# A recurrence in six staggered streams over step-major Wx, accumulated onto a bank that VectorE filled

**Profile.** How to read it: one execution, slowest core, us unless ns; L and a number is a source line. 1 busy time by engine, 2 the same in 40 slices (tenths; PEclk the granted TensorE clock), 3 DMA queues, 4 the chain that set the end, 5 groups by cost and what they waited for, 6 DMA issues and landing times.

```text
span 1357.0 us, 21710 instructions
## 1 busy us (share of the span) xinstructions
PE 1256.5 (93%) x6288; PEld 1148.3 (85%) x6288; DVE 1023.1 (75%) x1465; ACT 806.0 (59%) x1521; POOL 611.4 (45%) x551
## 2 busy tenths in 40 slices
PE   5999999999999999999999999999996999999800
PEld 5999999999999999999999999999995766555400
DVE  5587877777777877787777777777778988977780
ACT  3556566665555555556556665555553998888600
POOL 3545554555454445445554554454552003640264
PEclk9999999999999999999999999999998999999955
DMA  8444444444444544454545454545334912990069
GB/s 136 69 72 73 73 82 72 73 77 76 71 73 79 85 80 80 76 118 76 119 78 119 75 125 73 118 77 125 65 83 103 374 52 82 365 403 3 0 239 377
DMA packets 365387, 155.97 MB, mean 115 GB/s; under 512 B 354688, under 2 KB 355616, under 8 KB 362528
## 3 DMA queue, kind: packets, MB, share of 16 engines
q1 hardware_dynamic: 364224, 154.97, 48.4%
q10 hardware_dynamic: 1120, 0.50, 0.2%
HBM read 78.35 MB, written 77.07 MB: 115 GB/s over the span
## 4 chain that ended last, share of the span: by engine, by line
PE 90%; issue 4%; POOL 3%; DVE 1%; DMA 1%; ACT 1%; POOLq 0%; SPq 0%; DVEq 0%; ACTq 0%
PE bank L485 62%; PE bank L555 16%; POOL wxB L763 2%; PE bank L508 2%; PE bank L518 2%; PE bank L519 2%; PE bank L509 2%; PE bank L523 2%; PE bank L525 2%; PE bank L524 2%; DMA work<-x 1%; POOL operands L727 0%; POOL extra L755 0%; DVE extra L918 0%; POOLq L87 0%
## 5 line engine op out<-in xcount | busy, mean ns | idle before, releaser
L485 PE MATMUL bank<-operands 128*128 128x392 f32 (+2 forms) x4608 | 891.5, 347 | 1.4 <-POOL operands L712 1.4
L485 PEld LDWEIGHTS bank<-operands 128*128 128x128 f32 x4608 | 842.5, 188 | 8.6 <-issue 1.9
L912 DVE RECIPROCAL extra<-extra 128x392 f32<-128x392 f32 x128 | 332.4, 2597 | 189.6 <-ACT extra L659 189.5
L727 POOL TENSOR_TENSOR operands<-extra,operands 128x392 fp32r<-128x392 f32 x128 | 138.9, 1085 | 303.9 <-ACT operands L642 303.9
L631 ACT ACTIVATE work<-bank,extra 64x56 f32<-64x56 f32 (+2 forms) x192 | 110.7, 577 | 163.3 <-PE bank L485 162.8
L642 ACT ACTIVATE extra<-bank 128x392 f32<-128x392 f32 x128 | 63.8, 499 | 205.2 <-PE bank L519 205.2
L727 POOL TENSOR_TENSOR operands<-work,operands 128x392 fp32r<-128x392 f32 x128 | 132.2, 1033 | 110.9 <-DVE operands L889 110.9
L719 POOL TENSOR_TENSOR operands<-work,operands 128x392 fp32r<-128x392 f32 (+1 forms) x128 | 126.4, 988 | 94.7 <-ACT operands L631 93.0
L712 POOL TENSOR_TENSOR operands<-work,operands 128x392 fp32r<-128x392 f32 x128 | 120.5, 963 | 12.2 <-ACT operands L615 12.2
L884 DVE SCALAR_TENSOR_TENSOR work<-extra,work 128x392 f32<-128x392 f32 x128 | 111.2, 869 | 13.3 <-DVE extra L877 10.7
L936 DVE SCALAR_TENSOR_TENSOR bank<-wxA,extra,bank 128x196 f32<-128x196 f32 (+1 forms) x194 | 104.3, 579 | 15.0 <-PE bank L555 6.7
(11 more groups left out here) (94 smaller groups left out, 1364.9 us busy)
## 6 DMA issues: line engine op xcount, KB each, us to landing
work<-x SPq DMA_DIRECT2D x64, 392.0 KB, 6.3
t_scratch<-work SPq DMA_DIRECT2D x256, 98.0 KB, 2.4
wx_scratch<-work SPq DMA_DIRECT2D x256, 98.0 KB, 2.4
extra<-t_scratch SPq DMA_DIRECT2D x20, 784.0 KB, 8.1
wxA<-wx_scratch SPq DMA_DIRECT2D x8, 1568.0 KB, 7.1
wxB<-wx_scratch SPq DMA_DIRECT2D x8, 1568.0 KB, 19.0
out<-wxA SPq DMA_DIRECT2D x16, 784.0 KB, 6.0
out<-wxB SPq DMA_DIRECT2D x16, 784.0 KB, 9.1
```

The costliest lines, as they stand in the source:

```text
L485: mm = pe.matmul(o[:, a - first:b - first, :], wk[:, n_conv, half, blk, dx, :], src[:, rows, dx:dx + W], start=(n == 0), stop=(n == last))
L727: pool.tensor_tensor(lo[:, n, :], whole[:, n, :], f32(hi[:, n, :]), ALU.subtract).then_inc(signal, 1)
L912: dve.reciprocal(rs_t[:, k % 2, :], sd_t[:, k % 2, :]).then_inc(rs_done, 1)
```

**Old kernel.**

| | before |
|---|---|
| time, median of three runs | 1354.01 us |
| the profiled execution: its own time | 1358.8 us |
| its span in the profile | 1357.0 us |
| busy PE / DVE / ACT / POOL in the span | 93% / 75% / 59% / 45% |
| first product of the recurrence (L555) | 1052.5 us |
| its last sigmoid ends | 1280.8 us |
| VectorE's projection product of a chunk (L896) | 558 ns |
| VectorE's statistics of a chunk (L902) | 567 ns |
| granted TensorE clock, mean | 0.967 |

**Task.**

```python
Wx = einsum('bti,hi->bth', tokens, W)
Wx = (flat - mean) * rsqrt(var + BN_EPS) * gamma + beta      # mean, var over B*T
def step(yt, wx_t):
    yt = sigmoid(wx_t + yt @ V.T)
    return yt, yt
_, ys = scan(step, y0, swapaxes(Wx, 0, 1))                   # 3136 steps
out = t + ys                                                 # back to NCHW
```

**Patch.** The scan has segments of 28 tokens in all slots and six streams of 2, 2, 3, 3, 3 and 3 slots, 112 columns a slot. `turns_of_streams` gives the one order in which all engines take them: streams 0 and 1 in every round and 2 in every second one, for 38 rounds; then two streams at a time, one halfway through and one new, in three phases of 19 rounds; then the last alone for 19. Wx is kept step by step, so that one step of all segments of a slot is 112 words side by side. VectorE writes each chunk's projection in that order into a buffer of a whole image, and the image is stored at once. VectorE fills a bank with scale*Wx+bias, up to two steps ahead of the stream, and TensorE's product accumulates onto it; each of four stream places has two banks. Eight products write the banks once beforehand. GpSimd adds the states, read at a stride, to t, which is loaded to the place of a slot before (to the staging buffer for slots 0 and 2), from the end of stream 0 on; the sums are stored slot by slot. The loops of the recurrence are unrolled, and the serial scan is fitted to the new layout.

```diff
 HKV = 2
 STOK = H * W
 SLOTS_ALL = B // 2
-SLOTS_W = SLOTS_ALL // 2
-SEG = [16, 28]
-SEGS = [STOK // n for n in SEG]
-GROUPS = [[(n, 1) for n in range(6)],
-          [(n, 2) for n in range(6, SLOTS_ALL, 2)]]
-STREAMS = max(len(g) for g in GROUPS)
-FIRST_SLOTS = sum(n for _, n in GROUPS[0])
+SLOTS_A = 7
+SLOTS_B = SLOTS_ALL - SLOTS_A
+SEG = 28
+PARTS = 2 * W // SEG
+SEGS = PAIRS * PARTS
 WARM = 10
-STEPS = [WARM + n for n in SEG]
-STATES = [1, 1 + STEPS[0], 1 + STEPS[0] + STEPS[1]]
-WARM_UNROLL, STEP_UNROLL = 5, 4
-PE_UNROLL = 3
+STEPS = WARM + SEG
+STREAMS = [(0, 2), (2, 2), (4, 3), (7, 3), (10, 3), (13, 3)]
+PHASES = [((0, 1), (0, 1, 2), 38), ((2, 3), (2, 3), 19), ((3, 4), (3, 4), 19), ((4, 5), (4, 5), 19), ((5,), (5,), 19)]
...
+def turns_of_streams():
+
+    taken = [0] * len(STREAMS)
+    for even, odd, rounds in PHASES:
+        for k in range(rounds):
+            for s in (odd if k % 2 else even):
+                yield s, taken[s]
+                taken[s] += 1
+    assert taken == [STEPS] * len(STREAMS), taken
+
+
...
-        wxA = ctx.enter_context(nc.sbuf_tensor("wxA", [P, SLOTS_W * STOK], F32))
...
         ones = cut_e(1)
         flag = cut_e(1)[0:1, :].bitcast(I32)
...
+        def states_of(slot, n=1):
+
+            return slots_of(slot, n).rearrange("p (a l k) -> p a l k", a=n, l=SEG)
+
+        def in_time(slot, h):
+
+            return slots_of(slot).rearrange("p (l m i) -> p i m l", l=SEG, m=PARTS)[:, h * PAIRS // 2:(h + 1) * PAIRS // 2]
+
+        def first_states(slot, n, shift):
+
+            return before[:, slot:slot + n, shift:shift + SEGS].rearrange("p a (i m) -> p a m i", m=PARTS)
+
+        def bank_of(s, n):
+
+            return ps[s % 4 * 2 + n % 2][:, 0:STREAMS[s][1] * SEGS]
+
+        def t_place(slot):
+
+            return stage.rearrange("p a n -> p (a n)") if slot in (0, 2) else slots_of(max(slot - 2, 0))
...
+            def store_wx(it, j):
+
+                n, slot, half = j % 2, it * (UNROLL // 2) + j // 2, j % 2
+                for par in range(2):
+                    to = wx_dram[slot, halves[half], :, par * PARTS // 2:(par + 1) * PARTS // 2, :]
+                    sp.dma_start(to.rearrange("c l m i -> c l (m i)"),
+                                 wx_t[halves[par], n, :].rearrange("p (l k) -> p l k", l=SEG)).then_inc(wx_out[n], 16)
...
+
+            def load_t(slot):
+
+                for h in range(2):
+                    sp.dma_start(t_place(slot)[:, h * UNIT:(h + 1) * UNIT],
+                                 pair_of(t_flat, slot)[:, h * UNIT:(h + 1) * UNIT]).then_inc(t_in[slot % 2][h], 16)
 
             load_t(0)
-            load_t(1)
-            for k in range(FIRST_UNITS):
-                sp.wait_ge(o_pool, k + 1)
-                store_out(STAGED_UNITS[k], o_slot[k // 2])
-                load_t(k + 2)
-                if k % 2 and k > 1:
-                    load_ahead(k // 2 - 1)
-            load_ahead(FIRST_SLOTS - 1)
-
-
-            by_pool, by_dve = FIRST_UNITS, 0
-            for k in range(UNITS - FIRST_UNITS):
-                if by_pool - FIRST_UNITS < (k + 1) * (len(STAGED_UNITS) - FIRST_UNITS) // (UNITS - FIRST_UNITS):
-                    sp.wait_ge(o_pool, by_pool + 1)
-                    store_out(STAGED_UNITS[by_pool], o_out)
-                    if by_pool + 2 < len(STAGED_UNITS):
-                        load_t(by_pool + 2)
-                    by_pool += 1
-                else:
-                    sp.wait_ge(o_dve, by_dve + 1)
-                    store_out(AHEAD_UNITS[by_dve], o_out)
-                    by_dve += 1
-            for n in range(FIRST_SLOTS):
-                sp.wait_ge(o_slot[n], 32)
-            sp.wait_ge(o_out, 16 * (UNITS - FIRST_UNITS))
+            for slot in range(SLOTS_ALL):
+                for h in range(2):
+                    sp.wait_ge(added, 2 * slot + h + 1)
+                    sp.dma_start(pair_of(out_flat, slot)[:, h * UNIT:(h + 1) * UNIT],
+                                 t_place(slot)[:, h * UNIT:(h + 1) * UNIT]).then_inc(stored[slot % 2], 16)
+                if slot == 0:
+                    sp.wait_ge(checked, 1)
+                    load_t(1)
+                    sp.wait_ge(stored[0], 32)
+                if slot + 2 < SLOTS_ALL:
+                    load_t(slot + 2)
+            for k in range(2):
...
-            def step(grp, s, stream, n, y_prev):
-
-                pe.wait_ge(y_ready[s], n)
-                pe.matmul(sums(grp, s, stream), vt_bd, y_prev, start=True, stop=True).then_inc(vy_ready[s], 1)
-
             pe.wait_ge(s_vt, 16)
+            pe.wait_ge(wxA_in, 16 * SLOTS_A)
+            pe.wait_ge(s_done, CHUNKS)
+            pe.wait_ge(sq_h, CHUNKS)
             pe.wait_ge(sd_done, CHUNKS)
-            for grp, streams in enumerate(GROUPS):
-                base = STATES[grp]
-                with pe.Fori(0, WARM // WARM_UNROLL) as it:
-                    for k in range(WARM_UNROLL):
-                        for s, stream in enumerate(streams):
-                            step(grp, s, stream, it * WARM_UNROLL + (base + k), first_states(grp, stream, 1, 1))
-                for s, stream in enumerate(streams):
-                    step(grp, s, stream, base + WARM, first_states(grp, stream))
-                with pe.Fori(0, (SEG[grp] - 1) // PE_UNROLL) as it:
-                    for k in range(PE_UNROLL):
-                        for s, stream in enumerate(streams):
-                            step(grp, s, stream, it * PE_UNROLL + (base + WARM + 1 + k),
-                                 segments(grp, stream)[:, :, :, it * PE_UNROLL + k])
-
-            pe.wait_ge(verdict_done, 7)
+            pe.wait_ge(wx_done, CHUNKS)
+            pe.wait_ge(f_dve, 2)
+            for bank in ps:
+                mm = pe.matmul(bank[:, 0:3 * SEGS], vt_bd, wxA[:, 0:3 * SEGS], start=True, stop=True)
+            mm.then_inc(primed, 1)
+
+            def step(s, n):
+                slot, count = STREAMS[s]
+                if n < WARM:
+                    y_prev = first_states(slot, count, 1)
+                elif n == WARM:
+                    y_prev = first_states(slot, count, 0)
+                else:
+                    y_prev = states_of(slot, count)[:, :, n - WARM - 1, :]
+                shape = "p (a k) -> p a k" if n > WARM else "p (a m i) -> p a m i"
+                dims = dict(a=count) if n > WARM else dict(a=count, m=PARTS)
+                need(pe, y_ready[s], n)
+                pe.wait_ge(seeded[s], n + 1)
+                pe.matmul(bank_of(s, n).rearrange(shape, **dims), vt_bd, y_prev, start=False, stop=True,
+                          skip_group_check=True).then_inc(vy_ready[s], 1)
+
+            for s, n in turns_of_streams():
+                step(s, n)
...
-            def step(grp, s, stream, n, dst):
-                act.wait_ge(pre_ready[s], n)
-                act.activation(dst, sums(grp, s, stream), ACT.Sigmoid, bias=wx_s[:, 9:10]).then_inc(y_ready[s], 1)
-
-            act.wait_ge(w_ready, 1)
-            for grp, streams in enumerate(GROUPS):
-                base = STATES[grp]
-                with act.Fori(0, WARM // WARM_UNROLL) as it:
-                    for k in range(WARM_UNROLL):
-                        for s, stream in enumerate(streams):
-                            step(grp, s, stream, it * WARM_UNROLL + (base + k), first_states(grp, stream, 1, 1))
-                with act.Fori(0, SEG[grp] // STEP_UNROLL) as it:
-                    for k in range(STEP_UNROLL):
-                        for s, stream in enumerate(streams):
-                            step(grp, s, stream, it * STEP_UNROLL + (base + WARM + k),
-                                 segments(grp, stream)[:, :, :, it * STEP_UNROLL + k])
+            def step(s, n):
+                slot, count = STREAMS[s]
+                act.wait_ge(vy_ready[s], n + 1)
+                if n < WARM:
+                    dst = first_states(slot, count, 1)
+                    src = bank_of(s, n).rearrange("p (a m i) -> p a m i", a=count, m=PARTS)
+                else:
+                    dst = states_of(slot, count)[:, :, n - WARM, :]
+                    src = bank_of(s, n).rearrange("p (a k) -> p a k", a=count)
+                act.activation(dst, src, ACT.Sigmoid).then_inc(y_ready[s], 1)
+
+            for s, n in turns_of_streams():
+                step(s, n)
...
+            def compare(s):
+
+                slot, count = STREAMS[s]
+                for k in range(slot, slot + count):
+                    assumed = first_states(k, 1, 1)[:, 0]
+                    pool.wait_ge(y_ready[s], STEPS)
+                    i = pool.tensor_tensor(assumed, assumed, states_of(k)[:, 0, SEG - 1, :].rearrange(
+                        "p (m i) -> p m i", m=PARTS), ALU.subtract)
+                i.then_inc(checked, 1)
+
+            for s, (first, count) in enumerate(STREAMS):
+                compare(s)
+                for slot in range(first, first + count):
+                    for h in range(2):
```

(129 more changed lines are left out.)

80 lines of the change are left out of this document (31 added, 49 removed).

**Effect.** The edit saved 3.4% of the run time.

The changed kernel takes 1309.42 us, the median of four runs (1300.70 to 1310.58), against 1353.26 us for the kernel before (four runs): a ratio of 0.9661 with a 95% interval of 0.9618 to 0.9705, so 44 us or 3.4% faster. The forecast was 1264 us in a range of 1225 to 1315: the right side and inside the range, but half of the forecast gain did not come. The profiled execution took 1310.07 us with a span of 1308.2 us.

The account below looks back on a forecast made before the run. PE was taken to bound the conv and projection stage, the chain or PE the recurrence's rounds, with GpSimd possibly binding instead. 1354 - 305 (recurrence and tail before) + 210 (after) + 5 (PE gaps) = 1264 us, range 1225 to 1315.

Parts of the forecast that it names:

- one stream's chain (product, sigmoid, product) or TensorE's work binds a round: Recurrence: a round of two streams takes 1.45 to 1.7 us, whichever of the two binds.
- the size of the rounds: Recurrence: 19 rounds of two small products at 1.25 us plus 95 at 1.52, about 168 us.
- two handovers between engines: Recurrence, within each round: two handovers cost 0.3 us together, beside product and sigmoid.
- The tail: Behind the streams: only stream 5's six half slots, 3.5 us each or more, with last store and flag 25 to 32 us.
- its total of 210 us: Recurrence and what follows it: the 305 us that hang on the change become 210.
- its sum for GpSimd: Output adds: 32 of about 4.6 us, 147 us after stream 0 ends roughly 52 us in, end at about 205 us.
- their sum of 305: Kernel before: recurrence from 1052 to about 1281 us plus 76 us of adding and storing, 305 us.
- Priming the banks: Before the recurrence's rounds: priming adds 4 us to their about 168 us.
- gaps of TensorE: Conv and projection stage: 5 us allowed for PE gaps, with DVE going to 87%.
- The way to a slower kernel: First stage: DVE's strided operations outrun the chunk, 2 us over in half of 128 chunks, 1390 us; slower has chance 0.06.

**Why the prediction was right in its side and wrong in its size.**

**What made the kernel faster.** The main cause is that the adding and storing of the output moved beside the recurrence: behind the last sigmoid the kernel before needed 73.0 us, the changed one 36.3 us, 37 of the 49 us between the two profiled spans (44 us between the medians). Before, 20 of the 32 adds of t stood there, now six. In the kernel before GpSimd waited there for a load of t between its adds, 2.2 to 4.3 us before each of the last four, with the DMA engines busy for 0.82 of the time from 1300 us on. With GpSimd's adds held back until all streams were done, and nothing else altered, the changed kernel took 1424.5 instead of 1309.4 us and 157.5 us behind the streams, slower than the kernel before, in which twelve adds ran beside streams already. The streams themselves were hardly slowed by the adds: they took 172.3 us up to the last phase with them and 171.9 us without.

**What the recurrence gave.** It went from 231.5 to 207.9 us, while the first stage and the priming of the banks took 11.5 us more. Filling the bank ahead, so that VectorE is out of the way from state to state, is needed for that with only two or three streams in flight: with VectorE put back between product and sigmoid the recurrence lasted 282.3 us and the kernel 1384 us. The forecast left open whether one stream's chain (product, sigmoid, product) or TensorE's work binds a round, that is one step of each of two streams, and put it at 1.45 to 1.7 us; with side-by-side states and at full clock it was 1.37 us, with two streams as with one, so the chain binds. States read side by side help to keep it short: before, a product of 224 columns read at a stride took 0.99 us from its start to its end, at one every 0.81 us, and now one of 336 columns takes 0.85.

**The step that failed: the size of the rounds, 168 us forecast and 207.9 measured.** The forecast priced nearly all products and sigmoids by rows whose states lie side by side. Ten of each stream's 38 steps keep their states four words apart, and the step at the handover reads them so too. These strided rows were in no term of its sum. There the product of 336 columns takes 1.44 us in the chain instead of 0.85 and the sigmoid 0.78 instead of 0.46, a round 2.29 instead of 1.37 us; and since a new stream warms up beside an older one, its slow rounds are the older one's rounds as well. With the warm-up states laid side by side up to the last of these steps, the recurrence took 168.2 us and the kernel 1271.0 us, 38 us less. That is the miss in its amount, and that it then comes to the forecast 168 us is luck. With the states side by side the 38 rounds up to the end of stream 0 took 47 us (53 by the forecast's prices), the 57 rounds of two streams 84 (87), and the last 19, most of them at half clock, 37 (29). A round had been priced at 1.52 us against 1.37, with two handovers between engines at 0.3 us against 0.06, and the fall of the clock had been left out.

**The clock.** In the last phase one stream is alone; TensorE was busy 3.21 us of 5 at a granted clock of 1.00 (2.4 GHz), in rounds with 0.83 us of products and 0.54 us idle, and then the clock fell to 0.50 (1.2 GHz) and each product went from 0.85 to 1.50 us. With the gap of each round filled by a product that nothing reads it stayed at 1.00, the last phase took 26 instead of 36 us, and the kernel 1300.9 us, 9 less. When the clock falls varies: in the run with the adds held back it fell some 10 us later into the phase, after twelve rounds instead of four.

**The tail.** The forecast's words put it at 25 to 32 us, but its total of 210 us for priming, recurrence and tail leaves 38 behind 4 and 168; neither that way (197 to 204 us) nor its sum for GpSimd (about 205) gives 210 as it stands. It took 36.3: six adds in 28.0 us, and 7 us for the last store and the end. An add with one operand read at a stride took 4.28 us (forecast 4.6, the plain one had 3.5). That GpSimd might bind was named and did not happen in the changed kernel, where it sat idle for 9.9 us before the last stream ended; with the warm-up states side by side it worked from stream 0's end with a single wait of 6 us, began the last comparison 1.3 us behind the last sigmoid, and just about did. The forecast also read the recurrence before as ending at 1281 us, with 76 us behind it; it ended at 1284.0, with 73.0, which leaves their sum of 305 as it was.

**The start.** Priming the banks took 7.2 us for the 4 forecast, at a granted clock of 0.68 (0.50 in the 6 us before), and the first stage's end came 3.6 us later, where 5 us had been allowed for gaps of TensorE; 2.0 of them were there when the last convolution products began.

**The way to a slower kernel did not come about.** The forecast's was that VectorE's projection product and statistics, now at a stride, would no longer fit into the time of a chunk, and the kernel would end at 1390 us. VectorE's projection product and statistics of a chunk went from 558 and 567 to 916 ns each, 0.7 us a chunk together (0.9 forecast, though ScalarE's 219 ns more for 224 words, which it took as its measure, give 0.77 for two operations of 392). VectorE went from 76% to 86% busy, and TensorE, which binds that stage, stayed busy without a gap from 100 to 900 us with 4388 records against 4391.

**What to carry to other kernels.**

When few streams are in flight, price a round by the slowest stream in it, form by form: look up for every step of it, the warm-up and the handover too, how far apart its operands lie. A layout that serves one shift at the end (here the handover) need hold only in the step that makes it. Work on an idle engine moved beside a chain-bound stage cost next to nothing here (0.4 us of 172), until that engine's own sum reaches the end, which a row of its cost times its count tells beforehand (32 adds of 4.28 us are 137 us).

**What was not expected of the hardware.**

VectorE's `tensor_tensor` of two SBUF operands (128x1776) behind the last comparison took 6.05 us in the changed kernel, in the one whose gaps in the last phase are filled by products, and in the one with VectorE put back between product and sigmoid, but 27.17 us both in the kernel with the warm-up states side by side and in the one with the adds held back. In all five it began 0.09 us or less after the first of GpSimd's last six adds (4.25 us each). In the changed kernel it got in after that add, and GpSimd's second and third add took 6.03 and 5.11 us; in the two with 27.17 us GpSimd's six adds took 25.4 us without a loss, and VectorE was done only 1.9 us behind the last. With the warm-up states side by side this operation stood in the chain that ended last, 9.2 us from GpSimd's last add to the end of the kernel instead of 6.9. What decides who gets in stays open. The kernel before shows the other side, in its timeline:

```profile
1298.42 13.69 DVE L958 TENSOR_TENSOR wxB<-wxB,wxA 128x1568 f32<-128x1568 f32 x8
...
1303.99 18.74 POOL L763 TENSOR_TENSOR wxB<-wxB,extra 128x1568 f32<-128x1568 f32 x2 [10.55 <-DMA extra<-t_scratch]
...
1315.87 2.58 DVE L969 TENSOR_REDUCE extra<-extra 128x1 f32<-128x1170 f32 x2
```

Of these two adds of GpSimd, 3.48 us in the median, one took 15.30 us, from 1303.99 us on: 3.4 us more than up to the start of VectorE's reductions at 1315.87 us, before which its two-operand rows and `tensor_scalar` ran without a gap. The Trainium skill ("SBUF — State Buffer", section "Who interferes with whom") says that a VectorE instruction with two SBUF inputs contends with a GpSimd instruction that reads SBUF. The rows agree on who contends. By the same section of the Trainium skill the loser is blocked for the winner's whole instruction; here the losers waited through a run of several, and the measurement decides.

The granted clock fell in the last phase although TensorE never stood idle for longer than 0.54 us in the rounds before.
